# Maxima and sums over the partitions: one TensorE product each in place of GpSimd's all-reduce

### Which function is being tuned?

```python
x = layernorm(x + mixer(x))          # in-projection, conv, scan in chunks, gate, RMS norm, out-projection
wu, wg, wd = (ternary_quant(w) for w in (W_up, W_gate, W_down))
x = layernorm(x + (silu(x @ wu.T) * (x @ wg.T)) @ wd.T)

def ternary_quant(w):
    scale = mean(abs(w)) + 1e-8      # one number for the whole matrix
    return clip(round(w / scale), -1, 1) * scale
```

### Which lines change?

The all-reduce on GpSimd is gone. For a maximum, TensorE multiplies the 128x1 column, broadcast as the 128x128 stationary operand, with the identity, so that every partition of a PSUM bank holds all 128 values in a row, and VectorE reduces that row. For a sum, TensorE multiplies with ones, and VectorE reads column 0. The products stand in TensorE's in-order queue, at the stages `setup`, `uscale` part 1 (second chunk of a tile, just ahead of that chunk's `y`), `zscale`, `oscale` and `fscale`, and each takes a bank of the first PSUM ring (`fills`, `emptied`). Semaphore counts are moved accordingly.

```diff
+            def spread(b, column, done):
+                pe.wait_ge(g_const, G_CONST)
+                te.matmul(b[:, 0:P], column.broadcast_to([P, P]), ident[:, :], start=True, stop=True).then_inc(done, 1)
+            def spread_umax(t):
+                pe.wait_ge(v_umax, t + 1)
+                spread(bank("umax", t), tile_scalars(t)[0], p_umax)
+                if kind == "setup":
+                    spread_umax(0)
+                    pe.wait_ge(v_xsc, 1)
+                    spread(bank("xmax"), tmp[0], p_xmax)
+                elif kind == "uscale" and i[1] == 1:
+                    spread_umax(i[0])
...
+                elif kind == "fscale":
+                    m = i[0]
+                    pe.wait_ge(v_fsc, 4 * m + 1)
+                    te.matmul(bank("fsum", m)[:, 0:1], ones[:, :].broadcast_to([P, P]), sum3[:, m:m + 1], start=True,
+                              stop=True).then_inc(p_fsum, 1)
...
                 ve.tensor_reduce(tmp[col], total, AX.X, ALU.max).then_inc(done, 1)
                 dv.wait_ge(reduced, 1)
+                ve.tensor_reduce(tmp[col + 1], b[:, 0:P], AX.X, ALU.max).then_inc(done, 1)
...
                 elif part == 1:
-                    dv.wait_ge(g_umax, t + 1)
+                    dv.wait_ge(p_umax, t + 1)
+                    ve.tensor_reduce(uall, bank_of["umax", t][:, 0:P], AX.X, ALU.max).then_inc(v_su, 1)
...
-                    dv.wait_ge(g_fsum, m + 1)
-                    ts(mean, mean, 1.0 / (DE * D), QUANT_EPS, ALU.mult, ALU.add).then_inc(v_fsc, 1)
+                    dv.wait_ge(p_fsum, m + 1)
+                    ts(mean, bank_of["fsum", m][:, 0:1], 1.0 / (DE * D), QUANT_EPS, ALU.mult, ALU.add).then_inc(v_fsc, 1)
...
-            def all_max(dst, src, done):
-                ge.partition_all_reduce(dst, src, P, RED.max).then_inc(done, 1)
-            def umax(t):
-                gp.wait_ge(v_umax, t + 1)
-                all_max(tile_scalars(t)[1], tile_scalars(t)[0], g_umax)
...
-                elif kind == "fscale":
-                    m = i[0]
-                    gp.wait_ge(v_fsc, 4 * m + 1)
-                    ge.partition_all_reduce(wsc[:, 32 + m:33 + m], sum3[:, m:m + 1], P, RED.add).then_inc(g_fsum, 1)
-                elif kind == "uscale" and i[1] == 0:
-                    umax(i[0])
```

More of the change, by code:

```diff
@@ L11 @@
 F8 = mybir.dt.float8e4
-RED = bass.bass_isa.ReduceOp
 P = 128
@@ L206, in build @@
         v_xsc, v_zsc, v_osc, v_fsc, v_fin = sem("v_xsc"), sem("v_zsc"), sem("v_osc"), sem("v_fsc"), sem("v_fin")
-        g_const, g_umax, g_xmax, g_zmax, g_omax, g_fsum = (
-            sem("g_const"), sem("g_umax"), sem("g_xmax"), sem("g_zmax"), sem("g_omax"), sem("g_fsum"))
+        p_umax, p_xmax, p_zmax, p_omax, p_fsum = (
+            sem("p_umax"), sem("p_xmax"), sem("p_zmax"), sem("p_omax"), sem("p_fsum"))
+        g_const = sem("g_const")
         g_wsc, g_fresh, g_xs, g_yd, g_sd, g_skip = (
@@ L373, in fills @@
                 return [(("dt", i[0]), 0)] if i[1] == 0 else []
+            if kind == "setup":
+                return [(("umax", 0), 0), (("xmax",), 0)]
+            if kind == "uscale":
+                return [(("umax", i[0]), 0)] if i[1] == 1 else []
+            if kind in ("zscale", "oscale"):
+                return [((kind[0] + "max",), 0)]
+            if kind == "fscale":
+                return [(("fsum", i[0]), 0)]
             if kind == "L":
@@ L392, in emptied @@
                 return a_xbc, 2 * (CT * i[0] + i[1] + 1)
+            if kind == "umax":
+                return v_su, 4 * i[0] + 1
+            if kind in ("xmax", "zmax", "omax"):
+                return {"xmax": v_xsc, "zmax": v_zsc, "omax": v_osc}[kind], 2
+            if kind == "fsum":
+                return v_fsc, 4 * i[0] + 2
             if kind == "dt":
@@ L563, in project @@
                 return ins
+            def spread(b, column, done):
[4 more added lines that the diff above has]
+                spread(bank("umax", t), tile_scalars(t)[0], p_umax)
             for stage in plan:
                 kind, i = stage[0], stage[1:]
-                if kind == "xbc":
+                if kind == "setup":
+                    spread_umax(0)
[3 more added lines that the diff above has]
+                    spread_umax(i[0])
+                elif kind == "zscale":
+                    pe.wait_ge(v_zsc, 1)
+                    spread(bank("zmax"), tmp[4], p_zmax)
+                elif kind == "oscale":
+                    pe.wait_ge(v_osc, 1)
+                    spread(bank("omax"), tmp[2], p_omax)
+                elif kind == "fscale":
[3 more added lines that the diff above has]
+                              stop=True).then_inc(p_fsum, 1)
+                elif kind == "xbc":
                     t, n = i
@@ L720, in scalar_program @@
                     for k in range(0, KD, 2):
-                        ac.wait_ge(v_su, 3)
+                        ac.wait_ge(v_su, 4)
                         act(uTs[:, 0, k:k + 2, :], uTf[:, k:k + 2, :], ACT.Copy,
@@ L729, in scalar_program @@
                     if n < WIN_X:
-                        ac.wait_ge(v_xsc, 4)
+                        ac.wait_ge(v_xsc, 5)
                     else:
-                        ac.wait_ge(v_zsc, 4)
+                        ac.wait_ge(v_zsc, 5)
                     act(Win[:, 0, :, col:col + src.shape[2]], src, ACT.Copy, scale=scale).then_inc(a_win, 1)
@@ L748, in scalar_program @@
                     src = stageO[k // 2][:, 2 * (k % 2):2 * (k % 2) + 2, :].rearrange("p x d -> p (x d)")
-                    ac.wait_ge(v_osc, 5)
+                    ac.wait_ge(v_osc, 6)
                     act(Wout[:, 0, 2 * k:2 * k + 2, :].rearrange("p x d -> p (x d)"), src, ACT.Copy,
@@ L888, in scalar_program @@
                     for k in range(0, KD, 2):
-                        ac.wait_ge(v_su, 3 * (t + 1))
+                        ac.wait_ge(v_su, 4 * (t + 1))
                         ac.wait_ge(p_z, 2 * NC * t)
@@ L914, in row_stats, with scale_of @@
                 ve.bn_aggr(mv, s6).then_inc(v_bn, 1)
-            def scale_of(total, reduced, done, top, inv, col, ready):
+            def scale_of(b, total, reduced, done, top, inv, col, ready):
                 ve.tensor_reduce(tmp[col], total, AX.X, ALU.max).then_inc(done, 1)
                 dv.wait_ge(reduced, 1)
+                ve.tensor_reduce(tmp[col + 1], b[:, 0:P], AX.X, ALU.max).then_inc(done, 1)
+                dv.wait_ge(done, 2)
                 ts(tmp[col + 1], tmp[col + 1], TINY, None, ALU.max).then_inc(done, 1)
-                dv.wait_ge(done, 2)
+                dv.wait_ge(done, 3)
                 ts(inv, tmp[col + 1], 1.0 / top, None, ALU.mult).then_inc(ready, 1)
                 ve.reciprocal(tmp[col], tmp[col + 1]).then_inc(done, 1)
-                dv.wait_ge(done, 3)
+                dv.wait_ge(done, 4)
                 ts(tmp[col], tmp[col], top, None, ALU.mult).then_inc(done, 1)
-                dv.wait_ge(done, 4)
+                dv.wait_ge(done, 5)
             def u_scale(t, part):
@@ L933, in u_scale @@
                 elif part == 1:
-                    dv.wait_ge(g_umax, t + 1)
+                    dv.wait_ge(p_umax, t + 1)
+                    ve.tensor_reduce(uall, bank_of["umax", t][:, 0:P], AX.X, ALU.max).then_inc(v_su, 1)
+                    dv.wait_ge(v_su, 4 * t + 1)
                     ts(uall, uall, TINY, None, ALU.max).then_inc(v_su, 1)
-                    dv.wait_ge(v_su, 3 * t + 1)
+                    dv.wait_ge(v_su, 4 * t + 2)
                     ve.reciprocal(su, uall).then_inc(v_su, 1)
-                    dv.wait_ge(v_su, 3 * t + 2)
+                    dv.wait_ge(v_su, 4 * t + 3)
                     ts(su, su, U_TOP, None, ALU.mult).then_inc(v_su, 1)
-                    dv.wait_ge(v_su, 3 * t + 3)
+                    dv.wait_ge(v_su, 4 * t + 4)
                 else:
@@ L1008, in vector_program @@
                     dv.wait_ge(a_abs, KD + 1)
-                    scale_of(abs_x, g_xmax, v_xsc, W_TOP, IN_INV, 0, v_inv)
+                    scale_of(bank_of["xmax",], abs_x, p_xmax, v_xsc, W_TOP, IN_INV, 0, v_inv)
                     dv.wait_ge(d_small, 96)
@@ L1024, in vector_program @@
                     dv.wait_ge(a_absz, KD)
-                    scale_of(abs_z, g_zmax, v_zsc, W_TOP, Z_INV, 4, v_inv)
+                    scale_of(bank_of["zmax",], abs_z, p_zmax, v_zsc, W_TOP, Z_INV, 4, v_inv)
                 elif kind == "oscale":
                     dv.wait_ge(a_abso, 4)
-                    scale_of(abs_out, g_omax, v_osc, W_TOP * NORM_GAIN, OUT_INV, 2, v_inv)
+                    scale_of(bank_of["omax",], abs_out, p_omax, v_osc, W_TOP * NORM_GAIN, OUT_INV, 2, v_inv)
                     ts(tmp[2], tmp[2], 1.0 / NORM_GAIN, None, ALU.mult).then_inc(v_osc, 1)
@@ L1033, in vector_program @@
                     hi, lo = (Wout[:, part, 2 * k:2 * k + 2, :].rearrange("p x d -> p (x d)") for part in range(2))
-                    dv.wait_ge(v_osc, 5)
+                    dv.wait_ge(v_osc, 6)
```

(3 more changed lines are left out.)

### What did one profiled run look like?

One profiled execution on the slowest core, in us unless ns is written; L12 is line 12 of the kernel. 1 busy time (PEld: TensorE's weight loads), 2 busy tenths in 40 slices (PEclk: granted clock), 3 DMA queues, 4 the chain that ended last, 5 costly groups with the idle time before them and its releaser, 6 DMA issues. The chain is left out here.

```text
span 1903.9 us, 23311 instructions
## 1 busy us (share of the span) xinstructions
PE 1667.7 (88%) x8720; PEld 877.9 (46%) x8720; DVE 1231.8 (65%) x2037; ACT 775.4 (41%) x1519; POOL 387.4 (20%) x462
## 2 busy tenths in 40 slices
PE   3648779979898999979999898989999899999898
PEld 1324434445444544445444454445444454445443
DVE  3866687557756667556776577556675667756534
ACT  4645434334533444234533345334442344334322
POOL 2013400134001420024101240014200241013300
PEclk8868789989999999989999899999999899999999
DMA  5144420001000000000100010000100000000000
GB/s 189 45 147 157 160 78 1 0 17 45 6 1 6 23 34 6 1 12 23 34 1 1 18 45 6 1 6 23 34 6 1 12 23 12 1 1 22 13 1 23
DMA packets 26833, 58.73 MB, mean 31 GB/s; under 512 B 5728, under 2 KB 6240, under 8 KB 24672
## 3 DMA queue, kind: packets, MB, share of 16 engines
q1 hardware_dynamic: 26720, 57.24, 8.7%
HBM read 48.85 MB, written 8.39 MB: 30 GB/s over the span
## 5 line engine op out<-in xcount | busy, mean ns | idle before, releaser
L692 PE MATMUL ps<-x1T,Wup 128*128 128x512 f16 x1024 | 243.7, 381 | 17.6 <-DVE work L1220 16.2
L561 PE MATMUL ps<-uTs,Win 128*128 128x512 f16 x960 | 227.8, 392 | 35.7 <-DVE Win L1021 30.7
L692 PE MATMUL ps<-x1T,Wgate 128*128 128x512 f16 x1024 | 243.1, 380 | 0.0
L701 PE MATMUL ps<-Wdown,hid 128*128 128x512 fp8e4 x1024 | 229.8, 379 | 6.6 <-DVE hid L1230 6.6
L561 PE MATMUL ps<-Win,uTs 128*128 128x512 f16 (+1 forms) x1152 | 204.5, 327 | 1.4 <-DVE work L1184 0.9
L1230 DVE TENSOR_TENSOR hid<-work,hid 128x512 f16<-128x512 f32 x128 | 98.0, 766 | 139.2 <-ACT hid L880 139.2
L1095 DVE SCALAR_TENSOR_TENSOR work<-work,cw 128x512 f32<-128x512 f32 x240 | 179.8, 749 | 5.7
L1141 DVE SCALAR_TENSOR_TENSOR work<-work,ps 128x512 f32<-128x512 f32 x64 | 43.8, 686 | 211.5 <-ACT work L822 211.5
L674 PE MATMUL ps<-Wout,work 128*128 128x512 f16 x768 | 171.7, 380 | 5.1 <-DVE work L1196 5.1
L871 ACT ACTIVATE work<-ps,wsc 128x512 f32<-128x512 f32 x128 | 87.2, 687 | 217.9 <-PE ps L692 216.2
L1326 POOL TENSOR_TENSOR work<-xtok,dts 128x1024 f32<-128x1024 f32 x32 | 61.3, 1917 | 532.0 <-ACT xtok L797 524.5
(11 more groups left out here) (164 smaller groups left out, 2357.5 us busy)
## 6 DMA issues: line engine op xcount, KB each, us to landing
uTf<-in_uT SPq DMA_DIRECT2D x8, 1024.0 KB, 5.6
hid<-in_W_upT SPq DMA_DIRECT2D x8, 1024.0 KB, 4.8
res<-in_u SPq DMA_DIRECT2D x32, 256.0 KB, 2.7
hid<-in_W_gateT SPq DMA_DIRECT2D x8, 1024.0 KB, 4.8
hid<-in_W_downT SPq DMA_DIRECT2D x8, 1024.0 KB, 5.2
out_y<-x SPq DMA_DIRECT2D x32, 256.0 KB, 2.0
hid<-in_W_inT SPq DMA_DIRECT2D x4, 512.0 KB, 8.3
work<-in_W_inT SPq DMA_DIRECT2D x1, 2048.0 KB, 12.3
```

The lines of the kernel that those rows point to most:

```text
L561: ins = te.matmul(dst, w if channels_out else x, x if channels_out else w, start=(k == 0 and wi == ui), stop=(k == KD - 1 and wi == 1))
L692: ins = te.matmul(b[:, :], Wm[:, k, e * P:(e + 1) * P], x1T[:, part, k, :], start=(k == 0 and part == 0), stop=(k == KD - 1 and part == 1))
L701: ins = te.matmul(b[:, :], hid[:, part, n, c * P:(c + 1) * P], Wdown[:, half * EH + n, :], start=(n == 0 and part == 0), stop=(n == EH - 1 ...
```

### How long did it take before?

| | |
|---|---|
| time, median of 3 | 1906.8 us |
| profiled execution: its own time / span | 1905.17 / 1903.9 us |
| TensorE (PE) busy | 1667.7 us (88%) |
| VectorE (DVE) busy | 1231.8 us (65%) |
| ScalarE (ACT) busy | 775.4 us (41%) |
| GpSimd (POOL) busy | 387.4 us (20%) |
| mean granted TensorE clock | 0.949 |

### Did it help?

Faster: a run takes 3.2% less time than it did.

The changed kernel took 1846.93 us (median of four executions, 1837.5 to 1848.77), the kernel before 1906.13 us: a ratio of 0.9678, 95% interval 0.9649 to 0.9707, so 59 us less. The forecast was 1832 us, between 1816 and 1850.

A forecast was written before the change was run, and what follows sets the result against it. TensorE was taken to set the pace in the steady tiles, stopped once a tile by GpSimd's all-reduce. Gains of 65 - 5 + 15 = 75 us from 1906.13 us gave a forecast of 1832 us, between 1816 and 1850.

The forecast's parts named there:

- The main cause: Steady tiles: GpSimd stands 6.11 us before and 6.70 us after its 0.38 us all-reduce, delaying the RMS factor and TensorE's transposes.
- The steady tiles: Six tiles that prepare a next one: 65 us from earlier transposes and clock, minus 5 for product and bank.
- The time until the transposes: First chunk of each steady tile: without the all-reduce, transposes start at 1499.9 instead of 1508.15, 8.2 us gained, six times.
- The clock: Stretch of 11.9 us after the transposes begin: granted clock 0.78 costs about 2.6 us, most of it regained, six times.
- the product and its PSUM bank: Steady tiles: TensorE's product and a ring bank that lets `y` wait for VectorE cost 0.9 us a tile, minus 5.
- The preparation and the first tile: Weight preparation and first tile: VectorE's waits for GpSimd, 8.4 and 7.1 us, shrink to some 3; 15 us gained in all.
- these stops: Weight preparation and first tile: TensorE stops in order for `zscale`, `oscale` and the sums; allowed for within the 15 us.
- The way it could have ended slower: TensorE's queue stands 9 us per steady tile at products, and projections come some 15 us later: 1920 us; slower given 0.02.

### Why was the prediction right, and what it mis-sized?

**The main cause.** The forecast said that GpSimd's all-reduce holds TensorE up by what stands around it, 6.11 us before and 6.70 us after an operation of 0.38 us, because the factor of the RMS norm, which TensorE's transposes wait for, queues behind it on GpSimd. That is shown. Six of the eight tiles (the second to the seventh, the steady tiles) each hold one such place, and TensorE's waits before the transposes from 300 to 1700 us fell from 64.4 to 12.9 us. With only the maxima of the second to the eighth tile moved to TensorE the kernel took 1852.2 us against 1903.68, 51.5 of the 59 us, although VectorE waited for none of these seven; with only the other seven reductions moved (the first tile's maximum, three weight maxima, three sums) it took 1901.9 us. With the all-reduce moved on GpSimd to right behind the factor, and nothing given to TensorE, it took 1927.63 us: the standstill then held up the layer norm. With each of the seven all-reduces done twice in a row it took 1905.02 us, so the standstill is paid per change between the all-reduce and GpSimd's other operations. The rows of the kernel before name the change itself, a pair of `MODIFY_POOL_CONFIG` per change on GpSimd's queue (here 16 for the 8 times that the factor came right behind an all-reduce):

```profile
L1351 POOL TENSOR_SCALAR st<-st x32: 181/190/2300, 142.3 to 1794.2; 128x1 f32<-128x1 f32 x32
L1351 POOLq MODIFY_POOL_CONFIG  x16: 82/83/83, 135.0 to 1499.3; - x16
```

The Trainium skill, GPSIMD Engine Reference, section 2.1 Instruction dispatch, says that this instruction can load new code and that the first call of a freshly loaded operation pays about 6 us that no instruction in the profile shows. The trace agrees, with 6.11 and 6.70 us, and shows that going back is paid as well.

**The steady tiles: 65 - 5 = 60 us expected.** The time until the transposes was put at 8.2 us a tile and measured 8.5 on average (51.0 in six). The clock was put at 2.6 us a tile ("most of" it in words, all of it in the 65), less 0.9 for the product and its PSUM bank. The stretch of the second chunk, where that net of 1.7 had to appear, gained 1.3 us a tile in an execution of 1837.5 us and 0.4 in one of 1848.37 us. This is the first term that was mis-sized: TensorE kept pauses of about 0.8 to 1.4 us in the first two chunks, and at the same pause the clock held in one execution and fell in another, 2.7 us each time. Other stretches of these tiles lost another 4.8 us in the slower execution. So the size of the gain from the clock is not one number, and the changed kernel's executions spread over 11 us on one chip (1840.7 to 1852.1) where those of the kernel before spread over 4.6 us there (1901.2 to 1905.8).

**The preparation and the first tile: 15 us expected, 9.4 to 10.6 in the traces.** Of the 9.4 to 10.6 us some 3.4 come from the second tile's maximum, which is made in the first tile: that much the trace with only the maxima of the second to the eighth tile moved had gained by then. The trace with only the other seven moved had gained 5.7, and its kernel was 1.8 us faster in all. Three things were missed there.

- GpSimd, freed of the 9.74 us after its second all-reduce, reached the clearing of the scan's state sooner; VectorE's wait for that fell from 15.2 to 4.9 us, and TensorE's next wait for a weight piece from 9.86 to 0.96. The forecast had no price for it. By the first chunk of the first tile 5.3 to 5.9 us were gained. The waits before and after:

```profile
DVE work L1090 <- POOL S L1317: 15.2, 1, 15.2
DVE work L1134 <- POOL S L1339: 4.9, 1, 4.9
```

- GpSimd's eight multiplications of weights therefore ran beside VectorE's first weight pieces. Two of those took 2.98 us instead of 1.41, and the first projection started at 23.15 us instead of 20.82. Of these 2.33 us, 0.80 have another source: VectorE had its maximum that much later (its next step at 19.32 us instead of 18.52), because the product and the reading of it took longer than the all-reduce here. The timeline of the kernel before, then of the changed one:

```profile
19.92 1.41 DVE L1021 SCALAR_TENSOR_TENSOR Win<-work,wsc,Win 128x512 f16<-128x512 f32 x2
...
28.23 4.03 POOL L1298 TENSOR_TENSOR x<-x,nw 128x512 f32<-128x512 f32 x4 [9.74 <-issue]
20.41 4.94 POOL L1332 TENSOR_TENSOR x<-x,nw 128x512 f32<-128x512 f32 x4 [16.44 <-DMA x<-in_W_outT]
...
21.47 2.98 DVE L1065 SCALAR_TENSOR_TENSOR Win<-work,wsc,Win 128x512 f16<-128x512 f32 x2
```

The Trainium skill, GPSIMD Engine Reference, section 1 Specifications, says that GpSimd shares its interfaces to SBUF with VectorE and contends with VectorE's instructions that have two SBUF inputs. The trace agrees: both operations are slower side by side than apart (4.94 us against 4.03, and 2.98 against 1.41).

- TensorE, in order, stood at the products for two of the sums over a weight matrix until VectorE reached them, and projections and `y` behind them came late. The forecast named these stops and counted too little for them. With these two products moved back in TensorE's queue the trace gained 14.1 us in the preparation and first tile, instead of 9.4 to 10.6. The two stops in the changed kernel:

```profile
165.94 0.38 PE L605 MATMUL ps<-wsc,ones 128*128 128x1 f32 x2 [3.43 <-DVE wsc L1085]
...
223.01 0.58 PE L605 MATMUL ps<-wsc,ones 128*128 128x1 f32 x2 [4.39 <-DVE wsc L1085]
```

**The way it could have ended slower** was that TensorE's queue would stand at each product as long as it stood for GpSimd. In the steady tiles it does not: no wait shows at the product, whose input is ready by then. TensorE's longest new wait in the second chunk, where the product stands, is 0.8 us; that the product's bank causes it is not shown, for with a bank of the other ring it stayed, at another place.

**The range** held, 1816 to 1850 us for 1846.93, but the time came out near its upper end, 15 us above the forecast; the two terms above account for it (in the 1848.37 us execution the steady tiles lack some 11 us of the 60, the preparation and first tile 5.6 of the 15).

### What carries over to other kernels?

Read what stands before and after a short GpSimd operation, not its own time: where "issue" is the releaser and the kind of operation changes, the idle time belonged to the change here, and it blocked whatever was queued behind. Moving the operation within the queue only moved the standstill (24 us slower); replacing it by operations that TensorE and VectorE run anyway removed it. A product put into TensorE's in-order queue should stand where its input is already there, and VectorE's share of the work behind what TensorE waits for: with VectorE's own reduction moved behind `y` and two products of sums moved back the kernel took 1829.89 us, by the ratios some 15 to 19 us less than the changed kernel.

### What did the runs show of the hardware beyond expectation?

- In the steady tiles of the kernel before GpSimd stood 5.8 to 6.4 us when it went over to the all-reduce and 6.7 to 7.3 us when it came back; a second all-reduce in a row took 0.4 us and no standstill.
- After the same instructions and the same 0.8 us pause of TensorE the clock stayed at 1.00 in one execution and fell to 0.65 over 6 us in another, with 2.7 us lost. With four moves made together (VectorE's reduction, the two products of sums, GpSimd's weight multiplications, each later, and the product's bank from the other ring) the four executions lay within 0.9 us at 1824.27 us, with mean clocks of 0.963 to 0.966.
- GpSimd and VectorE slowed each other: side by side, four 128x512 multiplications on GpSimd took 4.94 us instead of 4.03, two scaled weight pieces on VectorE 2.98 instead of 1.41.
